# Graph kernel, plain sums: five edge rows per gather index, 592-byte rows, four staging slots, one register load per four groups

**Trace summary.** One profiled execution on the slowest core, in us unless ns is written; L12 is line 12 of the kernel. 1 busy time (PEld: TensorE's weight loads), 2 busy tenths in 40 slices (PEclk: granted clock), 3 DMA queues, 4 the chain that ended last, 5 costly groups with the idle time before them and its releaser, 6 DMA issues. The chain is left out here.

```text
span 19521.4 us, 242492 instructions
## 1 busy us (share of the span) xinstructions
PE 8572.7 (44%) x55493; PEld 7168.9 (37%) x55494; DVE 10961.4 (56%) x21349; ACT 1796.7 (9%) x4271; POOL 10712.0 (55%) x10611
## 2 busy tenths in 40 slices
PE   0016100244444444453454456555345644563455
PEld 0005100244443344443444445555224522451245
DVE  8996000355555555554555566666545654665466
ACT  0000000000000000000000011111231033113300
POOL 2467775377773777747777547777104600550065
PEclk9999999555555555555555566666556755775576
DMA  0000000334443343433443433333578857875787
GB/s 7 0 1 2 1 1 12 82 104 104 104 103 68 104 104 104 104 68 103 104 105 104 80 94 99 99 99 99 136 216 243 225 149 216 250 188 158 216 252 187
DMA packets 1641217, 2192.86 MB, mean 112 GB/s; under 512 B 402376, under 2 KB 1130626, under 8 KB 1640584
## 3 DMA queue, kind: packets, MB, share of 16 engines
q0 software_dynamic: 446720, 1015.63, 22.1%
q1 hardware_dynamic: 970140, 765.62, 11.9%
q10 hardware_dynamic: 223920, 407.73, 7.7%
HBM read 1442.46 MB, written 475.96 MB: 98 GB/s over the span
## 5 line engine op out<-in xcount | busy, mean ns | idle before, releaser
L1372 POOL DMA_INDIRECT arena<-gat_table,idx_stage x5280 | 5219.3, 989 | 2383.1 <-issue 1659.4
L2058 POOL DMA_INDIRECT arena<-edge_rows,idx_stage x1728 | 1633.9, 946 | 4003.7 <-ACT idx_stage L2046 3523.2
L1300 PE MATMUL ps_sum<-arena 128*128 128x100 f32 x14080 | 3080.7, 408 | 499.6 <-DVE arena L1680 414.6
L1300 PEld LDWEIGHTS ps_sum<-arena 128*128 128x128 f32 x14080 | 2918.5, 316 | 568.3 <-issue 568.3
L1295 DVE TENSOR_TENSOR acc<-acc,ps_sum 128x100 f32 x7040 | 1808.5, 257 | 1449.6 <-issue 458.9
L1256 POOL DMA_INDIRECT arena<-kv_table,idx_stage x1760 | 1756.9, 998 | 764.4 <-issue 562.9
L1978 PE MATMUL ps_rows<-arena 128*128 x5280 | 1385.3, 444 | 1758.3 <-issue 1413.5
L1487 PE MATMUL ps_dst<-arena 128*128 x5280 | 757.3, 189 | 2626.5 <-DVE arena L1286 2397.8
L591 POOL DMA_INDIRECT edge_pairs<-pair_stage,place_stage x1664 | 1593.4, 958 | 508.2 <-issue 508.2
L2078 PE MATMUL ps_sum<-arena 128*128 128x96 bf16 (+1 forms) x20736 | 1335.1, 242 | 972.7 <-DVE acc L2111 913.9
L2078 PEld LDWEIGHTS ps_sum<-arena 128*128 128x128 bf16 x20736 | 1263.5, 120 | 1045.4 <-DVE acc L2111 984.8
(11 more groups left out here) (287 smaller groups left out, 9936.6 us busy)
## 6 DMA issues: line engine op xcount, KB each, us to landing
edge_rows<-acc SPq DMA_DIRECT2D x660, 640.0 KB, 3.5
dloc_rows<-dloc_row_dram ACTq DMA_DIRECT2D x1555, 256.0 KB
arena<-arena SPq DMA_DIRECT2D x660, 400.0 KB
arena<-gat_table,idx_stage POOLq DMA_INDIRECT x5280
arena<-kv_table,idx_stage POOLq DMA_INDIRECT x1760
arena<-edge_rows,idx_stage POOLq DMA_INDIRECT x1728
edge_pairs<-pair_stage,place_stage POOLq DMA_INDIRECT x1664, 2.1
gat_table<-arena SPq DMA_DIRECT2D x42, 350.0 KB
```

Of the source, the lines that this page charges most:

```text
L1300: last = nc.tensor.matmul(ps_sum[:, k // 4, (k % 4) * P:(k % 4) * P + width], onehot[:, r, k, :], rows[:, r, k, 0:width], start=True, stop ...
L1372: nc.gpsimd.indirect_dma_start(out=g.gat_ring[:, r, k, :], out_offset=None, in_=g.gat_table[:, :], in_offset=bass.IndirectOffsetOnAxis(ap= ...
L2058: nc.gpsimd.indirect_dma_start(out=bf16_ring[:, r, k].rearrange("p s w -> p (s w)"), out_offset=None, in_=g.edge_rows[:, :], in_offset=bas ...
```

**Old kernel.**

| | us |
|---|---|
| median of 3 runs | 19524.16 |
| lowest, highest | 19517.58, 19528.36 |
| the profiled execution | 19523.07 |
| its span | 19521.4 |
| first plain sum: `expand_rows`, 220 groups | from 13884.8 to 14834 |
| first plain sum: `run_sums`, 144 groups | from 14837 to 15588 |

**Reference program.**

```python
for i in range(depth):                       # depth = 2
    h_self = x @ W1[i] + b1[i]
    h_nb = x @ W0[i] + b0[i]
    agg = jax.ops.segment_sum(h_nb[edge_src], edge_dst, num_segments=n)
    x = jnp.concatenate([h_self, agg], axis=-1) @ W2[i] + b2[i]
    x = x / jnp.std(x, axis=-1, ddof=1, keepdims=True)
...
messages = x[src] @ W + b
out = jax.ops.segment_sum(messages, dst, num_segments=num_nodes)
deg = jnp.clip(jax.ops.segment_sum(ones, dst, num_segments=num_nodes), 1.0, None)
return out / deg[:, None]
```

**Change tried.** A run holds 5 rows instead of 4, so that there are fewer indices (S falls from 576 to 496 columns of 128 by the formula of the head), each of which fetches more. A row of the table is 296 bf16 values, 592 bytes, instead of 320 values, 640 bytes. Indices that belong to no run get a row number out of range, and the gather is told to skip such rows. `expand_rows` loops over four groups at a time: the 32 tile numbers of four groups are loaded ahead of the first, and there are four staging slots and four slots for the broadcast load. The plan that finds the runs divides by 5 instead of shifting, with one more product and a few VectorE operations.

```diff
-RUN = 4
+RUN = 5
 S_MAX = ((E + SPARE * NT * NT) // RUN + NT * (P - 1)) // P
-ROW_W = 320
+ROW_W = 296
-KEY = ROW_W // 2 - 1
+KEY = DEG // 2 + 1
+NO_ROW = 1 << 20
+STAGES = 4
...
+                dve.wait_ge(run_product, 6)
+                done(nc.vector.scalar_tensor_tensor(
+                    out=plan.no_run[:].rearrange(halves, h=2), in0=plan.run_no[:].rearrange(halves, h=2),
+                    scalar=1.0 / RUN, in1=b.ps_t[:, :, 0:S // 2], op0=ALU.mult, op1=ALU.subtract))
+                done(nc.vector.tensor_scalar(out=plan.no_run[:], in0=plan.no_run[:], scalar1=-0.5,
+                                             scalar2=float(NO_ROW), op0=ALU.is_ge, op1=ALU.mult))
+                done(nc.vector.tensor_tensor(plan.super_base[:], plan.super_base[:], plan.no_run[:], ALU.add))
+                done(nc.vector.tensor_tensor(plan.run_no[:], plan.run_no[:], plan.no_run[:], ALU.add))
...
-    g.row_build = g.acc_flat[:, 0:GROUP * ROW_W].rearrange("p (r k w) -> p r k w", r=2, k=GROUP)
+    build = STAGES * GROUP * ROW_W // 2
+    g.row_build = g.acc_flat[:, 0:build].rearrange("p (r k w) -> p r k w", r=STAGES, k=GROUP)
+    g.spread_ids = g.acc_flat[:, build:build + STAGES * GROUP * P // 2].bitcast(BF16)\
+        .rearrange("p (r e) -> p r e", r=STAGES)
...
+            ROUNDS = 2 * STEPS // STAGES
...
-                with pe.Fori(0, STEPS) as i:
-                    for r in range(2):
-                        q = i * 2 + r
-                        node_tiles = load_node_tiles(nc, g, mybir.EngineType.PE, q)
+                with pe.Fori(0, ROUNDS) as i:
+                    node_tiles = load_node_tiles(nc, g, mybir.EngineType.PE, i, size=STAGES * GROUP)
+                    for r in range(STAGES):
+                        q = i * STAGES + r
                         pe.wait_ge(onehot_t_ready, q + 1)
                         for half, kept in enumerate((kept0, kept1)):
                             pe.wait_ge(kept, q + 1)
                             for k in range(half * HALF, (half + 1) * HALF):
                                 last = nc.tensor.matmul(
-                                    ps_rows[:, k:k + 1, 0:DEG], g.node_onehot_t[:, r, k, :],
-                                    g.parts[:, bass.ds(node_tiles[k], 1), :], start=True, stop=True)
+                                    ps_rows[:, k:k + 1, 0:DEG], g.node_onehot_t[:, r % 2, k, :],
+                                    g.parts[:, bass.ds(node_tiles[r * GROUP + k], 1), :], start=True, stop=True)
                             last.then_inc(expanded, 1)
...
-                with sp.Fori(0, STEPS) as i:
-                    for r in range(2):
-                        q = i * 2 + r
+                with sp.Fori(0, ROUNDS) as i:
+                    for r in range(STAGES):
+                        q = i * STAGES + r
...
                                 in_offset=bass.IndirectOffsetOnAxis(ap=g.run_stage[:, r, k:k + 1], axis=0),
+                                bounds_check=ROW_END - 1, oob_is_err=False,
                             ).then_inc(landed[r], 16)
```

More of the change, by code:

```diff
@@ L61 @@
 CHUNK_GROUPS = CHUNK // GROUP
+assert T % (4 * GROUP) == 0
 LAG = 3
@@ L72 @@
 BIG = 1e30
+WHOLE = float(1 << 23)
 LN_EPS = 1e-5
@@ L278, in run_plan_buffers @@
         sb(name, [NT, NT]) for name in ("edges", "runs", "runs_t", "row", "slot_t", "shift_t", "step_t", "zeros"))
-    plan.runs_i, plan.blocks_i = sb("runs_i", [NT, NT], I32), sb("blocks_i", [NT, 1], I32)
-    plan.total, plan.blocks, plan.supers, plan.first, plan.super_first, plan.super_end, plan.beyond = (
-        sb(name, [NT, 1]) for name in ("total", "blocks", "supers", "first", "super_first", "super_end", "beyond"))
+    plan.blocks_i = sb("blocks_i", [NT, 1], I32)
+    plan.total, plan.blocks, plan.supers, plan.first, plan.super_first, plan.super_end, plan.beyond, plan.run_count = (
+        sb(name, [NT, 1]) for name in ("total", "blocks", "supers", "first", "super_first", "super_end", "beyond", "run_count"))
     plan.of_super, plan.super_no, plan.step = (sb(name, [NT, S]) for name in ("of_super", "super_no", "step"))
     plan.reach = sb("reach", [NT, S + GROUP])
-    plan.node_first = sb("node_first", [NT, P])
+    plan.node_first, plan.run_end = sb("node_first", [NT, P]), sb("run_end", [NT, P])
     plan.reached = sb("reached", [NT, 2, GROUP, P])
-    plan.super_base, plan.run_row, plan.run_no = (sb(name, [P, S]) for name in ("super_base", "run_row", "run_no"))
+    plan.super_base, plan.run_row, plan.run_no, plan.no_run = (
+        sb(name, [P, S]) for name in ("super_base", "run_row", "run_no", "no_run"))
     plan.run_row_i = sb("run_row_i", [P, S], I32)
@@ L403, in _, with rounded_up_runs @@
                 done = Chain(dve, run_steps)
+                def rounded_up_runs(to, given):
+                    done(nc.vector.tensor_scalar(out=to, in0=given, scalar1=float(RUN - 1), scalar2=None,
+                                                 op0=ALU.add))
+                    done(nc.vector.tensor_scalar(out=to, in0=to, scalar1=1.0 / RUN, scalar2=0.5 / RUN - 0.5,
+                                                 op0=ALU.mult, op1=ALU.add))
+                    done(nc.vector.tensor_scalar(out=to, in0=to, scalar1=WHOLE, scalar2=None, op0=ALU.add))
+                    done(nc.vector.tensor_scalar(out=to, in0=to, scalar1=-WHOLE, scalar2=None, op0=ALU.add))
                 def rounded_up(to, whole, given, size):
@@ L425, in _ @@
                 rounded_up(plan.blocks[:], plan.blocks_i[:], plan.total[:], P)
-                rounded_up(plan.runs[:], plan.runs_i[:], plan.edges[:], RUN)
+                rounded_up_runs(plan.runs[:], plan.edges[:])
                 dve.sem_inc(run_given, 1)
@@ L434, in _ @@
                 done(nc.vector.tensor_reduce(plan.total[:], plan.runs_t[:], AX, ALU.add))
+                done(nc.vector.tensor_copy(plan.run_count[:], plan.total[:]))
                 rounded_up(plan.supers[:], plan.blocks_i[:], plan.total[:], P)
@@ L457, in _ @@
                                              op0=ALU.mult, op1=ALU.mult))
+                done(nc.vector.tensor_scalar(out=plan.run_end[:], in0=g.ones[0:NT, :],
+                                             scalar1=plan.run_count[:], scalar2=plan.first[:],
+                                             op0=ALU.mult, op1=ALU.add))
                 dve.sem_inc(run_given, 1)
@@ L472, in _ @@
                                              scalar1=1.0 / P, scalar2=None, op0=ALU.mult))
+                dve.sem_inc(run_given, 1)
+                dve.wait_ge(run_product, 6)
[6 more added lines that the diff above has]
+                done(nc.vector.tensor_tensor(plan.run_no[:], plan.run_no[:], plan.no_run[:], ALU.add))
                 dve.sem_inc(run_given, 1)
@@ L494, in _ @@
                 dve.wait_ge(run_starts_used, S // GROUP)
-                done(nc.vector.tensor_scalar(out=plan.run_row_i[:], in0=plan.run_row[:], scalar1=float(ROW_END),
-                                             scalar2=0.0, op0=ALU.min, op1=ALU.max))
+                done(nc.vector.tensor_scalar(out=plan.run_row_i[:], in0=plan.run_row[:], scalar1=0.0,
+                                             scalar2=None, op0=ALU.max))
                 dve.sem_inc(run_given, 1)
@@ L525, in _ @@
                     nc.tensor.transpose(plan.ps_turn[0:NT, 0:NT], square[:], ident).then_inc(run_product, 1)
-                for n, given in enumerate((plan.slot_t, plan.step_t, plan.node_first)):
+                for n, given in enumerate((plan.slot_t, plan.step_t, plan.node_first, plan.run_end)):
                     pe.wait_ge(run_given, n + 3)
                     for h in range(2):
-                        last = nc.tensor.matmul(b.ps_t[0:P if n == 2 else NT, h, 0:S // 2], given[:],
+                        last = nc.tensor.matmul(b.ps_t[0:P if n >= 2 else NT, h, 0:S // 2], given[:],
                                                 plan.of_super[:, h * (S // 2):(h + 1) * (S // 2)],
@@ L532, in _ @@
                     last.then_inc(run_product, 1)
-                pe.wait_ge(run_given, 6)
+                pe.wait_ge(run_given, 7)
                 def find_starts(i, q, r):
@@ L551, in _ @@
             def _(sp):
-                sp.wait_ge(run_given, 6)
+                sp.wait_ge(run_given, 7)
                 sp.dma_start(g.super_base_dram[:, :], plan.super_base[:]).then_inc(runs_stored, 16)
                 sp.dma_start(g.super_tile_dram[:, :], plan.super_tile[:]).then_inc(runs_stored, 16)
-                sp.wait_ge(run_given, 7)
+                sp.wait_ge(run_given, 8)
                 sp.dma_start(g.run_row_dram[:, :], plan.run_row_i[:]).then_inc(runs_stored, 16)
@@ L1932, in expand_rows, with load_ids @@
         ps_rows = ctx.enter_context(nc.psum_tensor("ps_rows", [P, GROUP, 512], F32, allow_name_mangling=True))
[L1933 to L1937, removed]
+        with phase(nc, "ids_loaded0", "ids_loaded1", "ids_loaded2", "ids_loaded3", "load_begun", "onehot_t_ready",
```

(41 more changed lines are left out.)

**Outcome.** The edit cost 1.2% of the run time.

| | before | changed |
|---|---|---|
| median, us | 19526.26 | 19761.66 |
| lowest to highest of 4 runs, us | 19517.58 to 19532.07 | 19757.33 to 19768.33 |
| span of the profiled execution, us | 19521.4 | 19755.2 |

The changed kernel is slower: ratio 1.0121, 95% interval 1.0104 to 1.0139. The forecast was 18800 us, faster.

A forecast was written before the change was run, and what follows sets the result against it. It took TensorE's loads to bound `expand_rows`, then PSUM's hand-off or DMA, and GpSimd's gathers to bound `run_sums`. 19524 - 400 - 330 = about 18800 us, range 18500 to 19200 us.

The forecast's parts named there:

- The step that failed: `expand_rows`: about 2.15 us a group for loading eight tile numbers and turning the loop, paid once in four groups after the change.
- The hand-off of PSUM: `expand_rows`, possible next bound: half a group's matmuls 1.05 us, then the 1.36 us copy, with signals about 2.8 us.
- 3.65 us a group: `expand_rows`: estimated time after the change, with part of the longer load exposed, from 4.25 us; 400 us less over 660 groups.
- DMA, as the other next bound: `expand_rows`, possible next bound: DMA when never idle, 0.73 x 4.25 = 3.1 us a group.
- `run_sums` takes 640 us a pass instead of 750: `run_sums`: groups fall from 144 to 124 at 5.15 us each, GpSimd setting the pace; 330 us less over three passes.
- VectorE's one-hots: `run_sums`: one-hots grow by a quarter, 2.29 to 2.86 us, VectorE's group near 4.8 us, still under GpSimd's.
- The strongest way to the other side: Both stages: costlier load leaves expansion no gain, slower 592-byte rows make them DMA-bound, about 19700 us; slower given 0.05.
- The first half: `expand_rows`: the load of 32 registers costs four times that of eight, so expansion gains nothing.
- the second half: Both stages: DMA moves 592-byte rows a fifth slower than 640-byte ones, which makes the stages DMA-bound.

**Why the prediction of 18800 us was wrong.**

**The main cause.** The changed kernel was slower, 19762 instead of 19526 us, because `expand_rows` grew by 546 us over the three sums while `run_sums` shrank by 323 us. `expand_rows` grew because TensorE's register loads were gathered into one of 32 numbers ahead of four groups. That load takes as long as the four loads of 8 did (10.28 against 4 x 2.58 = 10.3 us), and while it runs no matmul does, nor, once the last group is copied, any copy: TensorE stands idle for 10.6 us. The loads of 8 had run beside the copies out of PSUM, the memory that takes TensorE's sums and that must be copied empty before the next group's matmuls write there. A block of 32 covers the copies of one group in four. The other three groups now wait for them: they start 2.57, 2.56 and 2.46 us after the one before, in the mean of the first sum, where 1.67 us passed before from the end of a load to the start of the next. With the loads of 8 alone put back into the changed kernel, it took 19190 us, ratio 0.9814 (0.9797 to 0.983) to the kernel before; the other way round, the kernel before with a load of 16 per two groups, and nothing else changed, took 20524 us, ratio 1.0495 (1.0478 to 1.0513).

The stages of these kernels come apart into loads and groups. A stage has 220 groups; the first load lies ahead of the first matmul, so its matmuls' first to last start holds one load fewer than there are. The last column is (stage - loads x mean load) / 220:

| kernel | stage, us | loads in it x mean, us | rest per group, us |
|---|---|---|---|
| before, 8 numbers | 932.3 | 219 x 2.58 | 1.67 |
| 592-byte rows alone, 8 numbers | 963.9 | 219 x 2.72 | 1.67 |
| changed, loads of 8 put back | 924 | 219 x 2.64 | 1.57 |
| before, 16 numbers for two groups | 1250.3 | 109 x 6.50 | 2.46 |
| changed, 32 numbers for four | 1115.8 | 54 x 10.28 | 2.55 |
| the same, 7/8 of stores left out | 947.6 | 54 x 7.68 | 2.42 |

Where a load stands ahead of each group, the rest is TensorE's own work between two loads: 0.39 us from the end of the load to the first matmul, then some 1.2 to 1.3 us to issue the eight weight loads and matmuls, until the next load begins. Where it doesn't, the rest is mostly the hand-off of PSUM, 2.56 us in the changed kernel's timeline: half a group's matmuls 1.18, ScalarE's copy 1.13, signals 0.25. The rise of 0.88 us x 220 groups is 194 us, less 10 us by which the loads' sum fell (219 x 2.58 to 54 x 10.28): the 184 us by which the first stage grew. As the last column is worked out from the stages, this sum closes by itself; the 2.56 us of the timeline is what bears it out.

**The step that failed: a group pays some 2.15 us for its load and the turn of the loop, and the change pays that once in four groups, with part of the longer load exposed.** The idle time read as "issue" was taken for a mostly fixed cost. It was a load that takes time per number, and the trace of the kernel before could have said so: four numbers on VectorE 0.95 us, eight 1.83 us there and 1.92 on TensorE in a quiet stretch. The first 32, before any store ran, took 7.53 us: again 0.24 us each. The Trainium skill, page "Runtime: NRT & Kernel Launch", section "Instruction fetch mechanics", states about 200 ns per register for loads of registers from HBM, even in bulk, and calls such loads round trips. These loads read SBUF, and the traces agree in kind, at 0.24 us in quiet and 0.32 to 0.41 us beside stores. The turn of the loop, which the change does make rarer, is small: from the end of a load to the start of the next pass 1.85 us with a turn between them and 1.50 without, so 55 turns less are 19 us a stage.

**The hand-off of PSUM takes about 2.8 us a group.** It was named as a next bound and was about right, 2.56 us; it had been reckoned with VectorE's copy of 1.36 us, and ScalarE's of 1.13 us sets it. What was missed is that the hand-off and the load had been running at the same time. The forecast let a part of the long load be exposed, and gave 3.65 us a group; all of it was exposed, on top of the hand-offs: with the 2.55 us of the table (10.28 + 4 x 2.55) / 4 = 5.1 us.

**DMA, as the other next bound, takes 3.1 us a group.** It never came to that: in the changed kernel the share was 0.64 of 5.15 us, which is 3.3 us. But with loads of 8 put back it was 0.94 of 4.23 us, 4.0 us a group. Had the loads cost nothing, the forecast's 3.65 us might still not have been reached with the narrow rows; no run shows it.

**`run_sums` takes 640 us a pass instead of 750.** Right: 642 us, at GpSimd's pace of 5.19 us a group (5.15 predicted), 124 groups for 144. VectorE's one-hots took 2.82 us (2.86 predicted). 323 us were gained, 330 predicted. That 5.15 was so close is luck: it stands above the 5.04 us that GpSimd took before, with no term named for the difference, and what filled it is the bounds check, 52 ns a gather or 0.21 us of GpSimd's time a group, which the forecast did not have. It had no term either for the groups without runs at the end of each pass, which took 8.1 us each before (47 gathers in 95 us) and 5.1 us with their rows skipped. With the empty runs fetched again, and no bounds check, a pass took 667 us and the kernel's ratio was 1.0153 instead of 1.0121.

**The strongest way to the other side: a load of 32 that costs four times one of 8, with transfers of 592-byte rows a fifth slower, DMA-bound in both stages, about 19700 us.** The time came out near this one, 19762 us, but by another mechanism, and that is luck: DMA bound neither stage. The first half, the load's price, came true. It was thought to leave `expand_rows` where it was, and only with the second half to cost time; the lost overlap made it 20% longer. The second half is real but small: narrow rows alone, in the kernel before, cost 111 us (ratio 1.006, 1.0043 to 1.0077), almost all in `expand_rows`, where loads grew from 2.58 to 2.72 us and stores landed in 5.7 instead of 3.5 us. In that kernel the DMA share rose from 0.73 to 0.90 in `expand_rows`, more than a fifth, and TensorE's loads still set the pace. With four slots and loads of 8, a kernel with the same narrow rows had a stage of 924 us, against 964 with two slots. Of these 40 us some 22 lie between the loads, where the loop turns half as often, and 18 in shorter loads (2.64 against 2.72 us); the cause of the 18 is open. The changed kernel with 640-byte rows was not measured, so what the narrow rows cost beside a load of 32 is open too.

**What to carry to other kernels.**

Before work is moved out of a loop to pay its cost once, find out whether the cost is fixed or per item: two sizes of the same instruction anywhere in the trace are enough to tell that. What an item costs beside other traffic is another matter: it was 0.32 us in loads of 8 and 0.41 us in loads of 16 here, against 0.24 us in quiet. "Issue" in a profile is a name for what the busy times don't count; look for the sequencer's own instructions on the line of the helper that makes them. And ask what runs in the shadow of the cost: taking a serial piece from between two groups gains little when it was covering a wait of about the same length, and costs when it comes back in one block that covers only one of four.

**What the runs showed of the hardware.**

- A register load from SBUF takes about 0.24 us per number in quiet: on TensorE 8 numbers 1.92 us and 32 numbers 7.53 us, on VectorE 1 number 0.29 us, 4 numbers 0.95 us and 8 numbers 1.83 us. There is nearly no fixed part that a longer load could share.
- Stores beside it make it longer: a load of 32 took 10.24 us with the stores and 7.68 us with seven eighths of their bytes left out, in one run. A load of 16 in the kernel before took 6.50 us, about 2.7 us more than 16 x 0.24, and the load of 32 has nearly the same excess (10.28 - 7.68 = 2.6 us). That the excess is the length of the backlog of stores when the load begins, and not a rate, fits both but was not tested.
- Storing rows of 592 bytes instead of 640, with nothing else changed, raised the share of the two queues of the stage from 0.73 at 216 GB/s to 0.90 at 194 GB/s. The stores' own packets hardly changed (32.4 to 33.6 ns); the broadcast loads' packets of 2048 bytes beside them went from 129 to 237 ns, but to only 126 ns in the changed kernel, whose rows are as narrow. In the gathers the effect was small, 753 against 750 us a pass.
- The bounds check of the indirect gather costs 52 ns per 128 indices (945 to 998 ns), and rows that it skips move nothing: in a stretch of 80 us near the end of a pass the DMA share was 0.03, with 63 gathers, 5.1 us a group, where fetching one and the same row kept DMA at 1.00 and took 6.9 us.
